# Score products of a softmax attention on two 64-row tiles instead of one 128-row tile with zeroed halves

**Profile.** How to read it: one execution, slowest core, us unless ns; L and a number is a source line. 1 busy time by engine, 2 the same in 40 slices (tenths; PEclk the granted TensorE clock), 3 DMA queues, 4 the chain that set the end, 5 groups by cost and what they waited for, 6 DMA issues and landing times.

```text
span 315.9 us, 4327 instructions; the slowest of 8 cores (310.2 to 315.9 us)
## 1 busy us (share of the span) xinstructions
PE 249.5 (79%) x1584; PEld 129.4 (41%) x1584; DVE 207.2 (66%) x392; ACT 166.1 (53%) x267; POOL 91.9 (29%) x85
## 2 busy tenths in 40 slices
PE   0397999866977759599969989299899999669752
PEld 0144545542544524247658768022222222353342
DVE  0221788998997996989985887305535444266956
ACT  4636334631510238565452553099799999506720
POOL 4020521013000174636352465403250505003410
PEclk9999999995897997979989999689999999976998
DMA  6942331000000060000000337960101000000001
GB/s 110 303 132 66 115 120 66 3 0 2 0 2 0 2 205 7 0 2 0 3 0 1 133 107 153 144 102 0 66 5 64 0 2 1 0 2 0 1 0 66
DMA packets 10227, 15.71 MB, mean 50 GB/s; under 512 B 1110, under 2 KB 7254, under 8 KB 10198
## 3 DMA queue, kind: packets, MB, share of 16 engines
q1 hardware_dynamic: 10204, 15.42, 18.6%
HBM read 13.32 MB, written 2.10 MB: 49 GB/s over the span
## 4 chain that ended last, share of the span: by engine, by line
PE 52%; DVE 26%; issue 9%; DMA 6%; ACT 4%; SPq 2%; POOL 1%; DVEq 0%; ACTq 0%; POOLq 0%
PE psum L1920 9%; PE psum L1910 8%; PE psum L682 7%; PE psum L1117 6%; DVE scored L870 3%; DMA w_qkvu<-in_w_qkvu 3%; PE psum L713 2%; PE psum L1606 2%; PE psum L1616 2%; PE psum L1884 2%; PE psum L1144 2%; DVE hidden L1474 2%; PE psum L732 2%; DMA k_stack<-key_parts 1%; DVE x L467 1%
## 5 line engine op out<-in xcount | busy, mean ns | idle before, releaser
L1941 ACT ACTIVATE prob<-psum 128x1024 f32<-128x1024 f32 x64 | 61.7, 1026 | 9.8 <-PE psum L1910 9.3
L1910 PE MATMUL psum<-q_stack,k_stack 128*128 128x512 f16 x128 | 34.5, 396 | 5.6 <-DMA q_stack<-query_parts 4.9
L1117 PE MATMUL psum<-xT,w_first 128*128 128x512 f16 x128 | 32.7, 411 | 4.0 <-DVE hidden L1279 2.7
L1920 PE MATMUL psum<-prob,v_all 128*32 128x512 f32 x256 | 33.8, 604 | 1.0 <-DVE tq_scale L543 1.0
L682 PE MATMUL psum<-xT,w_qkvu 128*128 128x512 f32 x48 | 23.1, 633 | 12.9 <-DMA w_qkvu<-in_w_qkvu 12.9
L1333 POOL TENSOR_TENSOR total<-total,square_h 128x512 f32<-128x512 f32 x14 | 21.0, 1501 | 20.3 <-ACT square_h L1180 20.0
L1910 PEld LDWEIGHTS psum<-q_stack,k_stack 128*128 128x128 f16 x128 | 10.3, 100 | 39.7 <-ACT prob L1941 25.2
L543 DVE TENSOR_SCALAR tq_scale<-psum 128x512 bf16<-128x512 f32 x8 | 5.5, 690 | 29.0 <-PE psum L529 29.0
L585 POOL TENSOR_TENSOR tq_diff<-tq_mag,tq_raw 128x1024 f32<-128x1024 bf16 x4 | 8.6, 2146 | 47.4 <-DVE tq_mag L569 47.4
L870 DVE TENSOR_TENSOR scored<-psum,decay 128x1024 f32<-128x1024 f32 x16 | 19.5, 1218 | 4.0 <-PE psum L713 3.6
L1117 PEld LDWEIGHTS psum<-xT,w_first 128*128 128x128 bf16 x128 | 13.1, 105 | 20.6 <-issue 5.1
(11 more groups left out here) (208 smaller groups left out, 514.3 us busy)
## 6 DMA issues: line engine op xcount, KB each, us to landing
tq_raw<-in_w_gu SPq DMA_DIRECT2D x4, 512.0 KB, 11.0
tq_raw<-in_w_proj SPq DMA_DIRECT2D x4, 512.0 KB, 3.5
k_stack<-key_parts SPq DMA_DIRECT2D x12, 128.0 KB, 4.1
xT<-in_xT SPq DMA_DIRECT2D x2, 512.0 KB, 9.2
w_qkvu<-in_w_qkvu SPq DMA_DIRECT2D x2, 512.0 KB, 10.9
x<-in_x SPq DMA_DIRECT2D x1, 1024.0 KB, 8.1
tq_raw<-in_w_fc SPq DMA_DIRECT2D x2, 512.0 KB, 3.8
key_parts<-parts SPq DMA_DIRECT2D x4, 256.0 KB, 3.1
```

Of the source, the lines that this page charges most:

```text
L1117: m = e.matmul(out, M.w_in[:, k, col:col + P], M.xT[:, g, part, k, :], start=first, stop=last, skip_group_check=True)
L1910: m = e.matmul(pairs[r][:, h * N:(h + 1) * N], A.k_stack[:, u, pair, kb * P:(kb + 1) * P], A.q_stack[:, u, pair, h, :], start=True, stop=T ...
L1920: m = e.matmul(out_bank(n)[j * HP:(j + 1) * HP, :], v_all[:, kb, u * HU + j, :], A.prob[:, n % 3 * 2 + j // 2, j % 2 * N:(j % 2 + 1) * N], ...
L1941: e.activation(A.prob[:, buf, :], pairs[k % 3][:, :], ACT.Exp, scale=SCORE_SCALE).then_inc(signals["a_exp"], 1)
```

**Timings so far.**

| what | value |
|---|---|
| median of 3 runs | 320.73 us (318.57 to 321.62) |
| profiled execution, its own time | 317.64 us |
| profiled execution, span of the slowest core | 315.9 us |
| TensorE matmuls busy | 249.5 us, 79% |
| VectorE busy | 207.2 us, 66% |
| ScalarE busy | 166.1 us, 53% |
| GpSimd busy | 91.9 us, 29% |
| mean granted TensorE clock, slowest core | 0.931 of full speed |
| score products, first to last | 204.1 to 269.3 us of the span |

**Reference program.**

```python
q = rope(x @ Wq.T + bq)
k = rope(x @ Wk.T + bk)
v = x @ Wv.T + bv
q = q.reshape(b, s, G, SUBH, QDIM).transpose(0, 2, 3, 1, 4)     # G = 16, SUBH = 1, QDIM = 16
k = k.reshape(b, s, G, HID // G).transpose(0, 2, 1, 3)
v = v.reshape(b, s, G, HID // G).transpose(0, 2, 1, 3)
scores = jnp.einsum('bgqtd,bgsd->bgqts', q, k) / math.sqrt(QDIM)
attn = jax.nn.softmax(scores, axis=-1)
out = jnp.einsum('bgqts,bgsd->bgqtd', attn, v)
return out.transpose(0, 3, 1, 2, 4).reshape(b, s, HID) @ Wo.T + bo
```

**Change tried.** The two score products of a pair contract over 64 rows each: the even head's over rows 0 to 63, the odd head's over rows 64 to 127. So the zeros beside each head's queries are not needed, `q_stack` is half as large, and its memset on GpSimd covers half the columns. The loads bring the same bytes to other places of `q_stack`. The four score products of a step, their order, their PSUM banks and every wait stay as they were.

```diff
-            A.q_stack = sb("q_stack1", [P, NU, 2, 2, OWN], F16)
+            A.q_stack = sb("q_stack1", [P, NU, 2, OWN], F16)
...
-            for stack in (A.q_stack[:, :, :, :, :], A.k_stack[:, :, :, :]):
+            for stack in (A.q_stack[:, :, :, :], A.k_stack[:, :, :, :]):
                 e.memset(stack.bitcast(F32), 0.0).then_inc(signals["stack_zero"], 1)
...
-                        src, dst = q_part_d[qp], A.q_stack[at:at + HD, :, :, odd, :]
+                        src, dst = q_part_d[qp], A.q_stack[at:at + HD, :, :, :]
                     e.dma_start(dst.rearrange("d u h t -> d (u h) t"), src.rearrange("(m g d) t -> g d m t", g=2, d=HD)[odd]).then_inc(signals[f"at_stack{g}"], 16)
...
+        def stack_rows(odd):
+            return slice(odd * QK_AT, (odd + 1) * QK_AT)
+
+
         def load_shifts(e, u):
             for g in range(2):
                 src = shift_d[u].rearrange("c (h g i) p -> g c h (i p)", g=2, i=NO)[g]
-                e.dma_start(A.q_stack[g * QK_AT:g * QK_AT + MROWS, u, :, g, :], src).then_inc(signals["gen_shift"], 16)
+                e.dma_start(A.q_stack[g * QK_AT:g * QK_AT + MROWS, u, :, :], src).then_inc(signals["gen_shift"], 16)
...
-                    r = n % 3
+                    r, rows = n % 3, stack_rows(j % 2)
                     pe.wait_ge("gen_max", HU * NO * u + max(0, n - 2))
                     for a in range(2):
-                        m = e.matmul(pairs[r][:, a * N:(a + 1) * N], A.q_stack[:, u, j // 2, j % 2, i * P:(i + 1) * P],
-                                     A.k_stack[:, u, j // 2, a * N:(a + 1) * N], start=True, stop=True, skip_group_check=True)
+                        m = e.matmul(pairs[r][:, a * N:(a + 1) * N], A.q_stack[rows, u, j // 2, i * P:(i + 1) * P],
+                                     A.k_stack[rows, u, j // 2, a * N:(a + 1) * N], start=True, stop=True, skip_group_check=True)
...
                     for h in range(2):
-                        m = e.matmul(pairs[r][:, h * N:(h + 1) * N], A.k_stack[:, u, pair, kb * P:(kb + 1) * P],
-                                     A.q_stack[:, u, pair, h, :], start=True, stop=True, skip_group_check=True)
+                        m = e.matmul(pairs[r][:, h * N:(h + 1) * N], A.k_stack[stack_rows(h), u, pair, kb * P:(kb + 1) * P],
+                                     A.q_stack[stack_rows(h), u, pair, :], start=True, stop=True, skip_group_check=True)
                     m.then_inc(signals["a_sum"], 1)
```

**Effect.** New time over old: 0.9746, so faster.

The kernel takes 311.53 us (median of 4 runs) where before takes 321.11 us. The ratio is 0.9746, 95% interval 0.9695 to 0.9797, so about 8.2 us less (6.5 to 9.8). In some executions of a kernel the cores of one die show a lower granted clock and take longer, so the ratios and the traces leave them out while the medians do not: 322.88 us is such a one of the kernel after, 326.15 and 329.74 us are two of four with half of the weighing left out, and 332.06 to 341.54 us three of four with both products of a pair on the same rows. The profiled execution took 311.91 us, its slowest core spans 310.1 us (before 315.9). The forecast was 318.0 us with a range from 315.3: the time fell through its lower end.

What follows compares the result with a forecast made beforehand. The prediction took ScalarE's exponentials to bound the attention, with TensorE equally full. Only ScalarE's gaps counted: 3.7 us, of which about 0.8 stays, giving 2.8 us off 321.11 us, so 318.0 us, between 315.3 and 320.9.

Steps and rivals of the forecast that it cites:

- ScalarE sets the pace at 0.98 us an exponential: Softmax attention: ScalarE's back-to-back exponentials, 1.96 us a step, set the pace; TensorE, about 1.97 us, has no slack.
- The gaps give 2.8 us: Softmax attention: ScalarE's idle time between exponentials that the faster scores would remove, 2.8 us, the whole forecast gain.
- 3.7 less 0.8: ScalarE's idle time ended by scores, without the wait before the first exponential, 3.7 us; about 0.8 stays, hanging on VectorE's scale.
- Scores take 0.5 us a step instead of 0.97: Softmax attention, TensorE: a pair's two products run side by side, so a step needs 1.5 us against ScalarE's 1.96.
- Half the memset lies off the path: GpSimd's memset of `q_stack`: the half saved, like the loads, was taken to add nothing to the gain.
- The way to the other side: Softmax attention: TensorE's clock drops to 0.50, eight such steps cost 8 us, kernel about 326 us; slower by over 1%: 0.11.

**Why the prediction was wrong.**

The cause of the outcome is two gains, each shown alone. In the attention, TensorE and not ScalarE was the engine that set the pace; the row tiles took 5.1 us from it (66.04 to 60.94 us, mean of eight cores; with the row tiles alone and the stack as before 60.47). Ahead of it, the halved memset took 2.9 us (89.76 to 86.84 us; with the small stack alone and 128-row products 86.96). Together that is 8.0 us, and 8.2 were measured (6.5 to 9.8 by the interval, so this agreement is not a proof of the split; the kernels with one of the two gains are).

- *ScalarE sets the pace at 0.98 us an exponential, so only the gaps can be won.* This step failed, and it is the first of the two that made the forecast miss. The prediction had both engines at the same length, 1.97 us a step for TensorE and 1.96 for ScalarE, and took the rate for ScalarE's own without anything that told the two apart. The exponentials before looked gapless, each lasting 1.02 us and starting 0.98 us behind the last in the mean, but TensorE needed 0.97 us of scores and 1.00 us of weighing for the two of a step, and 0.98 is half of that. ScalarE's own pace is 0.904 us from start to start: 42 in a row took 38.60 us after the change, and the same 38.60 us with the old products and half of the weighing left out. The kernel before shows it as well: on its slowest core the first eight exponentials took 7.44 us, with starts 0.90 to 0.92 us apart, while TensorE had made only scores until its first weighing. Of the 5.1 us, 2.0 are gaps of over 0.15 us (3.77 to 1.80 us) and 3.1 are the pace (62.27 to 59.14 us for the rest, some 0.5 us of the 62.27 being waits of about 0.02 us between pairs). The forecast's sum held only the gaps. The Trainium skill, "ScalarE: Activation LUTs", section "What ACT_TABLE_LOAD costs", has ACTIVATE at one element per cycle and lane at 1.2 GHz, 186 ns + 0.833 ns per column, with back-to-back ones overlapping by about 93 ns; by it an estimate for 1,024 columns is 946 ns. The trace has 904, which is what counts, and both lie under the 980 that the prediction took.
- *The gaps give 2.8 us.* Right in kind, too large: 2.0 were won (the prediction's own terms, 3.7 less 0.8, give 2.9). The gap between units went from 1.34 to 0.82 us, as forecast (0.8); the small ones went; but at the start of the attention gaps of 0.2 to 1.1 us remained or came, most of them while the clock still stood at 0.50 or keys were on their way.
- *Scores take 0.5 us a step instead of 0.97, because row tiles overlap.* Right: four products take 0.53 us from their first start to the next weighing. With both of a pair on the same 64 rows they took 0.97 again. The Trainium skill, "TensorEngine Tiling (Array Packing)", section "Key Properties", says that "Tiles operate independently"; these runs agree.
- *Half the memset lies off the path.* This step failed too: the sum had the memset at nothing, and it was worth 2.9 us. No instruction of a compute engine waits for the memset by a semaphore (the loads of the stacks do, some 90 us later), but VectorE's normalisation of the last four tiles stands still beside it: 5.8 to 6.0 us with the whole memset, 4.26 with half of it, 1.38 with both memsets moved behind it. TensorE then waits 2.69 us for its next block instead of 0.97, and its clock falls to 0.58 where it stays at 1.00; the twelve products behind that take 4.45 us and not 2.76. The Trainium skill, "GPSIMD Engine Reference", section "Key points", says that GpSimd "shares its SBUF interfaces with VectorE", with contention for VectorE instructions in a 2-port mode or with two SBUF inputs; the Trainium skill, "VectorE: DVE Perf Modes", section "Mode 2×_2P — use both read ports for one tensor", puts a float32 tensor-scalar operation from SBUF in that mode. The held instruction is one. Two SBUF inputs met no contention beside a memset here (0.68 us for a two-input operation of 128x512), but did beside GpSimd's sums (1.76 us for the same).
- *The way to the other side: TensorE, idle for a quarter of each step, loses its clock in the new pauses.* It did not happen: on all eight cores the clock is 1.00 from 10 us behind the first exponential on. Over the whole attention it was 0.93 to 0.95 instead of 0.97 to 0.99, as it came back to 1.00 about 6 us behind the first score product instead of 3 to 4 (two cores of each kernel). With half of the weighing left out it was 0.96 to 0.99 and the attention 1.1 us shorter (59.78 us); whether the clock makes that difference no run isolates.

What stays open: the stretch behind the attention is 0.75 us longer in the mean after (44.20 us against 43.45). In all seven kernels its length on a core goes with the clock granted there: 41.6 to 42.3 us at 0.93 or 0.94, 42.8 to 44.1 at 0.89 or 0.90, 44.1 to 46.2 at 0.85 or 0.86, 46.2 to 47.9 at 0.79 to 0.83. The three kernels with the faster attention have the longest means (44.2 to 45.1 us, the four others 43.4 to 44.2), and no run shows whether the one causes the other. With it, 0.4 us more ahead of the last linear tile and 0.3 us less just ahead of the first exponential, the mean span of the eight cores falls by 7.2 us (313.3 to 306.1).

**What to carry to other kernels.**

Two engines that alternate show the same rate, whichever of them sets it. An engine without idle time in the profile need not be at its own speed: look at the chain of waits, whose lines in this attention were all TensorE's, and look for what one operation costs where nothing holds it. Here the first eight exponentials of the kernel before, which started before TensorE had its full load, showed the faster pace already.

An instruction off the path by its semaphores can still stand in another engine's way. Before a memset is called free, look at what runs beside it: one instruction of 5003 ns among others of 0.4 us, ending with the memset, is the sign. Moving the memset is not a cure by itself: with both memsets behind the held instruction GpSimd's next work came late and without pauses, one of VectorE's instructions beside it took 1.75 us instead of 0.68, and the kernel took 319.5 us, 0.9967 of before (0.9933 to 1.0002). And a pause of TensorE costs more than its length where its clock falls behind it.

**What the runs showed of the hardware.**

- A float32 tensor-scalar instruction of VectorE from SBUF to SBUF was not slowed by GpSimd's memsets but held until one of them ended (5003 ns instead of 0.4 us; 3295 ns where the memsets were 1.7 us shorter). Of two memsets back to back it sat out both on two cores; on six it ran between them, and the next one was held until the second ended (1.55 and 3.67 us). Each ended 0.14 us after a memset. Beside such memsets, other operations of VectorE ran at full speed (0.75 us for line 1279, which reads SBUF and PSUM; 0.68 us for line 1290, with two inputs from SBUF). Beside GpSimd's two-input sums line 1290 took 1.76 us.
- Exponentials of 128x1024 start every 0.904 us when their input waits for them, although they are recorded as 1.02 to 1.55 us long then, and as 1.02 us when the input comes just in time (means over the 64: 1204 ns after, 1026 before). A longer mean duration in the profile belonged to the faster stretch.
- The return of TensorE's clock differed between kernels that were all busy. On one core of the kernel before it stood at 1.00 from about 204 us, some 4 us behind the first score product; on a core of the kernel whose 64-row products lay behind each other it stood at 0.50 until about 230 us, over 30 us behind the first, with TensorE busy throughout.
